# Decoder layer on eight cores: the next diagonal built before the own blocks on GpSimd, the last merges in a bank of their own, weight turns and quantising re-ordered, shorter steps in the feed-forward tail

### What does this kernel compute?

```python
# _L0_attn_ref, cut
q, k, v, z = split(x @ W_qkvz); b_gate, a = split(x @ W_ba)
q, k, v = split(silu(causal_conv(concat([q, k, v]), w)))     # 4 taps
beta = sigmoid(b_gate); g = -exp(A_log) * softplus(a + dt_bias)
def step(S, xs):                                             # for each token
    S = S * exp(g_t); pred = k_t @ S
    S = S + outer(k_t, (v_t - pred) * beta_t); o_t = q_t @ S
x1 = o * silu(z); x1 = x1 * rsqrt(mean(x1 * x1) + EPS) * (1.0 + norm_weight)
attn = x1 @ W_out
# _L0_ffn_ref: per-row scale 127 / max|x| for activations, 1 / mean|w| for weights
h = silu(bitlinear(x, w1)) * bitlinear(x, w3); y = bitlinear(h, w2)
```

### What was edited?

- GpSimd: `spread_beta` of the next step comes before `own_blocks` of this one; `own_blocks` waits for it.
- The last step's merges write bank 0 instead of bank 7, and so need not wait for the gating of the step before; the step-6 transposes of the output go to banks 2 and 7.
- The turns of the context and the weights are dealt out anew: the first group now behind `merge16`, not ahead of it; the last three behind the last `turn_out` instead of ahead of it. Of `keep_busy`, 4, 4 and 6 become 3, 4 and none. ScalarE copies group 5 behind `square_out`.
- VectorE in the last step with scores: `set_x32` ahead of `spread_rows`, `set_t32` ahead of the taps; `turn_inverse` ahead of scaling w1, `set_l16` ahead of rounding it.
- Feed-forward: `down_proj` of the second sequence has no `keep_busy` ahead of it, each product waits for its own piece of hT rather than for all three, and the output scale s2 is computed once for both sequences, behind the quantising.

```diff
@@ -213,7 +213,11 @@
 
         def out_bank(c, n):
 
-            return bank[(2 - 2 * n) if c.it == STEPS - 2 else 6 + n]
+            return bank[(2 + 5 * n) if c.it == STEPS - 2 else 6 + n]
+
+        def y_bank(b):
+
+            return bank[0 if b.it == STEPS - 1 else 7]
 
         def x_bank(b):
 
@@ -249,7 +253,7 @@
             wt_groups.append((tiles[n:n + 4], flat[:, n * P:(n + 4) * P]))
         flat = m.ctxT[:].rearrange("p k n -> p (k n)")
         ctx_group = ([(m.ctx[:, b, k * P:(k + 1) * P], P, 0) for k in range(DC) for b in range(NB)], flat)
-        WT_BANKS, WT_FREE = (3, 6, 0, 5, 3, 3, 0, 2, 3, 0), {4: 1, 5: 5, 8: 6, 9: 7}
+        WT_BANKS, WT_FREE = (3, 6, 5, 2, 3, 2, 3, 2, 3, 0), {4: 1, 6: 5, 7: 6, 8: 7}
         wt_all = [ctx_group] + wt_groups
 
         block = c.enter_context(nc.Block())
@@ -379,6 +383,8 @@
                     pool.wait_ge(blk_done, f.it)
                 if f.it >= 2:
                     pool.wait_ge(wo_scaled, f.it - 1)
+                if f.it < STEPS - 1:
+                    pool.wait_ge(diag_done, f.it + 2)
                 for q in range(NQ):
                     rows = slice(q * Q, (q + 1) * Q)
                     last = pool.tensor_tensor(own[rows].rearrange("p h n t -> p h (n t)"), AT[f.par][rows, :, rows],
@@ -422,10 +428,10 @@
                 pool.wait_ge(ul_set, NQ * (f.it + 1))
 
             def one(f, b, c, a):
+                if a is not None:
+                    spread_beta(a)
                 if f is not None:
                     own_blocks(f)
-                if a is not None:
-                    spread_beta(a)
                 if a is not None and a.it == 0:
                     mask_halves()
                 if f is not None:
@@ -554,12 +560,10 @@
                 pe.wait_ge(xm_done, XM * b.it + 1)
                 pe.wait_ge(halves, 2 * NQ)
                 pe.wait_ge(v_done, b.it + 1)
-                if b.it == STEPS - 1:
-                    pe.wait_ge(xg_done, 2 * b.it)
                 for i in range(HB):
                     for q in range(NQ):
                         rows = slice(q * Q, (q + 1) * Q)
-                        last = nc.tensor.matmul(bank[7][rows, i * BASE:(i + 1) * BASE], L16[rows, i, :], V[rows, i, 1, :],
+                        last = nc.tensor.matmul(y_bank(b)[rows, i * BASE:(i + 1) * BASE], L16[rows, i, :], V[rows, i, 1, :],
                                                 start=True, stop=True)
                 last.then_inc(u_done, 1)
 
@@ -582,7 +586,7 @@
                 for i in range(HB):
                     for q in (0, 2):
                         rows, low = slice(q * Q, (q + 1) * Q), slice((q + 1) * Q, (q + 2) * Q)
-                        last = nc.tensor.matmul(bank[7][rows, i * Q:(i + 1) * Q], X32[low, i, :], U[b.par][low, i, low],
+                        last = nc.tensor.matmul(y_bank(b)[rows, i * Q:(i + 1) * Q], X32[low, i, :], U[b.par][low, i, low],
                                                 start=True, stop=True)
                 last.then_inc(u_done, 1)
 
@@ -601,7 +605,7 @@
                 pe.wait_ge(xm_done, XM * b.it + 3)
                 pe.wait_ge(u1_set, b.it + 1)
                 for i in range(HB):
-                    last = nc.tensor.matmul(bank[7][TOP, i * 2 * Q:(i + 1) * 2 * Q], X64[LOW, i, :], U[b.par][LOW, i, LOW],
+                    last = nc.tensor.matmul(y_bank(b)[TOP, i * 2 * Q:(i + 1) * 2 * Q], X64[LOW, i, :], U[b.par][LOW, i, LOW],
                                             start=True, stop=True)
                 last.then_inc(u_done, 1)
 
@@ -612,7 +616,7 @@
                 if b.it == SUMMED - 1:
                     pe.wait_ge(ffn_chain, 1)
                 if b.it == STEPS - 1:
-                    pe.wait_ge(wt_copied, 4)
+                    pe.wait_ge(wt_copied, 3)
                 for h in range(2):
                     for kb in range(G):
                         last = nc.tensor.matmul(bank[5 + h][:, kb * T:(kb + 1) * T], U[b.par][:, h * G + kb, :], rhs[b.par][:, h * G + kb, :],
@@ -622,6 +626,8 @@
             def read_out(b):
 
                 pe.wait_ge(mt_done, b.it + 1)
+                if b.it == STEPS - 1:
+                    pe.wait_ge(xgt_copied, 2 * b.it)
                 for h in range(2):
                     pe.wait_ge(u_copied, 2 * b.it + h + 1)
                     for n in range(NB):
@@ -636,7 +642,7 @@
                 pe.wait_ge(xg_scaled, c.it + 1)
                 for n in range(NB):
                     if c.it == STEPS - 2:
-                        pe.wait_ge(*((rhs_done, 2 * STEPS), (wt_copied, 3))[n])
+                        pe.wait_ge(*((wt_copied, 4), (xg_done, 2 * (STEPS - 1)))[n])
                     elif b is not None:
                         if n == 1:
                             pe.wait_ge(u0_set, b.it + 1)
@@ -673,15 +679,15 @@
                         pe.wait_ge(ffn_chain, 4)
                         pe.wait_ge(u_copied, 2 * (STEPS - 1))
                     if n == 2:
-                        pe.wait_ge(z_done, 2 * STEPS)
-                    if n == 3:
                         pe.wait_ge(xg_done, 2 * (STEPS - 1))
                     if n == 4:
                         pe.wait_ge(ffn_chain, 6)
-                    if n == 6:
+                    if n == 5:
                         pe.wait_ge(xgt_copied, 2 * (STEPS - 1))
                     if n == 7:
                         pe.wait_ge(ffn_chain, 8)
+                    if n == 9:
+                        pe.wait_ge(u2_set, STEPS)
                     if n in WT_FREE:
                         pe.wait_ge(wt_copied, WT_FREE[n])
                     at = 0
@@ -692,14 +698,13 @@
 
             def drain(b, c):
 
-                turn_weights(0, 1)
                 merge16(b)
-                turn_weights(1, 3)
-                keep_busy(4, 2)
+                turn_weights(0, 3)
+                keep_busy(3, 7)
                 x32(b)
                 turn_weights(3, 4)
                 merge32(b)
-                keep_busy(4, 2)
+                keep_busy(4, 7)
                 x64(b)
                 turn_out(None, b, c)
                 merge64(b)
@@ -709,8 +714,6 @@
                 out_proj(c, 0)
                 turn_weights(5, 7)
                 out_proj(c, 1)
-                turn_weights(7, len(wt_all))
-                keep_busy(6, 6)
 
             def one(f, b, c, a):
                 if f is None and b is not None:
@@ -732,6 +735,9 @@
                     x32(b)
                 if c is not None:
                     turn_out(f, b, c)
+                if c is not None and c.it == STEPS - 1:
+                    turn_weights(7, len(wt_all))
+                if c is not None:
                     out_proj(c, 0)
                 if c is not None and c.it != STEPS - 3:
                     out_proj(c, 1)
@@ -883,7 +889,7 @@
                 act.wait_ge(u_done, 3 * b.it + 1)
                 for q in range(NQ):
                     rows = slice(q * Q, (q + 1) * Q)
-                    last = nc.scalar.activation(U[b.par][rows, :, q * Q + BASE:(q + 1) * Q], units(bank[7][rows], BASE), ACT.Copy)
+                    last = nc.scalar.activation(U[b.par][rows, :, q * Q + BASE:(q + 1) * Q], units(y_bank(b)[rows], BASE), ACT.Copy)
                 last.then_inc(u0_set, 1)
 
             def set_u32(b):
@@ -891,13 +897,13 @@
                 act.wait_ge(u_done, 3 * b.it + 2)
                 for q in (0, 2):
                     rows, low = slice(q * Q, (q + 1) * Q), slice((q + 1) * Q, (q + 2) * Q)
-                    last = nc.scalar.activation(U[b.par][rows, :, low], units(bank[7][rows], Q), ACT.Copy)
+                    last = nc.scalar.activation(U[b.par][rows, :, low], units(y_bank(b)[rows], Q), ACT.Copy)
                 last.then_inc(u1_set, 1)
 
             def set_u64(b):
 
                 act.wait_ge(u_done, 3 * b.it + 3)
-                nc.scalar.activation(U[b.par][0:2 * Q, :, 2 * Q:T], units(bank[7][0:2 * Q], 2 * Q), ACT.Copy).then_inc(u2_set, 1)
+                nc.scalar.activation(U[b.par][0:2 * Q, :, 2 * Q:T], units(y_bank(b)[0:2 * Q], 2 * Q), ACT.Copy).then_inc(u2_set, 1)
 
             def copy_u(b):
 
@@ -940,14 +946,13 @@
                 set_u16(b)
                 square_out(c)
                 roots(None, c)
-                copy_weights(0, 2)
+                copy_weights(0, 1)
                 set_u32(b)
-                copy_weights(2, 4)
+                copy_weights(1, 4)
                 copy_out(c)
                 set_u64(b)
                 copy_weights(4, 5)
                 copy_u(b)
-                copy_weights(5, 6)
                 square_out(b)
 
             def one(f, b, c, a):
@@ -967,9 +972,11 @@
                     square_queries(f)
                     tap0(f, 3)
                 if c is not None and c.it == STEPS - 1:
-                    copy_weights(6, len(wt_all))
+                    copy_weights(5, 7)
                 if c is not None:
                     copy_out(c)
```

(37 more changed lines are left out.)

### What does the profiler show before the change?

One profiled execution on the slowest core, in us unless ns is written; L12 is line 12 of the kernel. 1 busy time (PEld: TensorE's weight loads), 2 busy tenths in 40 slices (PEclk: granted clock), 3 DMA queues, 4 the chain that ended last, 5 costly groups with the idle time before them and its releaser, 6 DMA issues. The chain is left out here.

```text
span 310.3 us, 8561 instructions; the slowest of 8 cores (303.2 to 310.3 us)
## 1 busy us (share of the span) xinstructions
PE 278.1 (90%) x3112; PEld 225.6 (73%) x3112; DVE 228.6 (74%) x805; ACT 185.7 (60%) x519; POOL 174.4 (56%) x372
## 2 busy tenths in 40 slices
PE   7895887699999999999997999999998598998882
PEld 6685676488768777886895788778866497887761
DVE  0379678766997898889789968997898338524783
ACT  1441393846776675779578756966774418363533
POOL 7036771878297858776875978487857750000000
PEclk9798899959999999999999999999999959999999
DMA  6358004700354073308404430621001000000001
GB/s 151 111 109 224 13 1 115 229 2 0 89 186 162 3 216 107 113 12 265 159 4 111 165 108 0 210 90 47 2 0 55 16 4 3 0 0 2 0 2 34
DMA packets 20137, 24.20 MB, mean 78 GB/s; under 512 B 1696, under 2 KB 15680, under 8 KB 20096
## 3 DMA queue, kind: packets, MB, share of 16 engines
q1 hardware_dynamic: 19504, 23.47, 25.2%
q10 hardware_dynamic: 592, 0.20, 0.3%
HBM read 23.36 MB, written 0.29 MB: 76 GB/s over the span
## 5 line engine op out<-in xcount | busy, mean ns | idle before, releaser
L1045 DVE SCALAR_TENSOR_TENSOR conv<-bank,taps_w,conv 128x254 f32<-128x254 f32 (+2 forms) x192 | 76.8, 469 | 8.2 <-ACT conv L811 8.0
L469 PE MATMUL bank<-xT,w_in 128*128 128x256 f32 x256 | 66.0, 405 | 3.3 <-issue 1.6
L469 PEld LDWEIGHTS bank<-xT,w_in 128*128 128x128 f32 x256 | 49.2, 202 | 11.4 <-issue 4.5
L408 POOL TENSOR_TENSOR inv<-inv,prod 128x120 f32<-128x120 f32 (+14 forms) x120 | 46.1, 384 | 9.4
L384 POOL TENSOR_TENSOR own<-AT,half_of 32x256 f32<-32x256 f32 x32 | 28.7, 897 | 38.0 <-DVE AT L1090 29.4
L405 POOL TENSOR_TENSOR prod<-rowb,inv 128x120 f32<-128x120 f32 (+14 forms) x120 | 38.4, 320 | 16.8 <-DVE rowb L1108 0.2
L811 ACT ACTIVATE conv<-bank,taps_w 128x256 f32<-128x256 f32 x62 | 25.8, 467 | 19.1 <-PE bank L469 19.1
L654 PE MATMUL bank<-wo,xgT 128*128 128x256 f32 x128 | 30.2, 386 | 2.1 <-ACT xgT L879 2.1
L474 PE MATMUL bank<-w_in,xT 128*128 128x512 f32 x64 | 30.2, 594 | 0.0
L654 PEld LDWEIGHTS bank<-wo,xgT 128*128 128x128 f32 x128 | 23.5, 190 | 6.7 <-ACT xgT L879 3.8
L824 ACT ACTIVATE mixed<-conv 128x512 f32<-128x512 f32 x32 | 20.0, 626 | 9.0 <-DVE conv L1045 9.0
(11 more groups left out here) (201 smaller groups left out, 548.1 us busy)
## 6 DMA issues: line engine op xcount, KB each, us to landing
w_in<-L_attn_W_qkvz SPq DMA_DIRECT2D x16, 512.0 KB, 7.6
w_in<-L_attn_W_qkvz SPq DMA_DIRECT2D x16, 256.0 KB, 5.3
wo<-L_attn_W_out SPq DMA_DIRECT2D x8, 512.0 KB, 4.0
egb<-eg_scratch SPq DMA_DIRECT2D x14, 256.0 KB, 7.9
w2s<-L_ffn_w SPq DMA_DIRECT2D x1, 704.0 KB, 6.4
w1s<-L_ffn_w SPq DMA_DIRECT2D x1, 640.0 KB, 4.8
w3s<-L_ffn_w SPq DMA_DIRECT2D x1, 640.0 KB, 4.9
x_sb<-x SPq DMA_DIRECT2D x1, 256.0 KB, 3.1
```

What stands on the lines that cost most here:

```text
L408: pool.tensor_tensor(inv[:, :, r + 1:BASE], inv[:, :, r + 1:BASE], pr, ALU.subtract).then_inc(inv_step, 1)
L469: last = nc.tensor.matmul(bank[j % 2][:, i * TOK:(i + 1) * TOK], w_in[f.par][:, k, tile_of(j, i), :], xT[:, k, :], start=(k == 0), stop=(k ...
L1045: dve.scalar_tensor_tensor(out=z[:, seqs, s:T], in0=y[:, seqs, 0:T - s], scalar=taps_w[:, TAPS - 1 - s, ch:ch + 1], in1=z[:, seqs, s:T], o ...
```

### What were the times without the change?

| | |
|---|---|
| time, median of 3 runs | 311.46 us (308.73 to 311.55) |
| profiled execution | 312.01 us; span of its slowest core, core 0, 310.3 us |
| spans of cores 0 to 7 | 310.3, 305.5, 306.4, 307.6, 305.6, 303.2, 303.3, 305.5 us |
| mean granted clock of cores 0 to 7 | 0.965, 0.970, 0.970, 0.962, 0.978, 0.978, 0.978, 0.979 |
| busy on core 0 | PE 278.1, VectorE 228.6, ScalarE 185.7, GpSimd 174.4 us |

### What did the forecast say?

In the steps TensorE is busy nearly throughout; savings stand where engines wait for each other: last inversion 1.3, drain 0.9 and 0.7, tail 1.6, sum 4.5 us, less a little. Expected 306.9 us, between 303.8 and 309.6.

### What happened to the run time?

Change in run time: +0.99%.

The changed kernel takes 313.18 us (median of 13 runs, the kernel before in the same measurements 311.08 us). The ratio is 1.0099, with a 95% interval of 1.0067 to 1.0132: slower by 1%, where 306.9 us was forecast. The profiled execution took 311.52 us; the span of its slowest core is 309.8 us.

The account below looks back on a forecast made before the run.

Parts of the forecast that it names:

- The last inversion: Last inversion: quantising moved behind the last transposed inverse lets GpSimd finish and TensorE start x16 some 1.3 us sooner.
- The tail: Feed-forward tail: second down projection loses about 1.0 us of idle products and 0.6 us waiting for copies, together 1.6 us.
- the drain: After the last inversion: first merge freed from context's turns and gating, about 0.9 us; norm sooner, counted at 0.7 us.
- building the diagonal in that wait moves only slack there: I count nothing for it: In the steps: GpSimd builds the diagonal while waiting for scores before its own blocks; nothing counted.
- the clock as a possible bonus only: Ahead of the read-out: a shorter idle wait may keep the clock from falling to half, giving the range's lower end.
- side case: Last turns or before second down projection: clock falls without idle products, and quantising delays last merges; 313 us, slower 0.05.

### Why was the prediction wrong?

The forecast was 306.9 us, faster by 1.5%; measured were 313.18 us, slower by 1% (ratio 1.0099, interval 1.0067 to 1.0132). The main cause is a pair. Building the next diagonal early held VectorE up, which cost every core 2.0 us; and in the drain a wait opened in TensorE behind which its granted clock fell to half on three cores of eight, which took back the 4 us that the change had saved them.

**The savings were sized about right.** Four were counted, 4.5 us together. The last inversion was to bring 1.3 us: the interval between the last two x16 (the first merge product of a step) fell from 25.46 to 24.20 us on the cores whose clock held. The tail was to bring 1.6 us: from the first up-projection product to the end core 0 took 16.12 us before and 14.74 after, so 1.4. All together: from the last x16 but one to the end the two undisturbed cores took 85.5 and 85.6 us before, and cores 1, 4, 6 and 7 of the changed kernel 81.5 to 81.7, so about 4 us; that leaves some 1.3 to 1.4 us for the drain, where 1.6 were counted.

**Step that failed first: "building the diagonal in that wait moves only slack there: I count nothing for it".** For GpSimd this is so; the diagonal did fit in its idle time. But VectorE works in that same time. While GpSimd multiplies out the diagonal (1.90 us), a small VectorE operation whose operands all lie in SBUF stands until it ends: 1.24 us instead of 0.17 in the first step, 0.73 instead of 0.42 in each middle step. VectorE was the engine that TensorE waited for at just these places. The first long wait of TensorE, for the scores of step 0, grew by 1.08 us on every core, and each of the four middle steps by 0.24 us, 2.0 us in all. With the diagonal put back behind the own blocks, all else as changed, that wait was again the one of before (3.57 us) and so were the steps (28.35 us), and the kernel took 309.03 us, ratio 0.9964 (0.9928 to 0.9999); the mean core came down from 306.1 to 304.0 us. Moving the diagonal alone in the kernel before gave the longer waits and steps (4.64 us, 28.59 us). The Trainium skill, page "SBUF — State Buffer", section "SBUF: two separate sides", calls the port pair that VectorE and GpSimd share "an exclusive lock, not a bandwidth split", taken for the whole instruction, and names VectorE operations with two SBUF inputs or in a two-port mode as those it concerns. The rows agree: the held operations end with GpSimd's, and those beside them that read one operand from PSUM keep their 0.28 us.

**Step that failed second: the clock as a possible bonus only.** The forecast said that a shorter wait before x16 might keep the clock up, and put the chance that it falls elsewhere into the unlikely side case. At the last x16 the bonus came: the clock fell there on six cores before and on one after. But it fell in two new places. The order on VectorE let TensorE finish the last x64 (the third merge product) earlier, while the value turns, which wait for ScalarE, came no earlier: small gaps became one wait of 1.44 us, behind which the granted clock fell to half (1.2 of 2.4 GHz) on five cores of eight. These cores came to the last x16 in 25.5 to 25.6 us instead of 24.2, but where nothing else happened the 4 us saved were still theirs at the end (81.6 to 81.7 us on three of them, 81.5 on the core that had no such fall). In the drain a wait opened ahead of the second merge stage, where it was 0.42 us before: the first merge comes sooner, the transposes for the next stage do not by as much, and three idle products stand there instead of four. It was 2.05, 2.04 and 1.03 us on the three cores whose clock then fell, and 0.79 to 1.02 on the five where it did not. The three took 85.7 to 86.7 us from the last x16 but one to the end instead of 81.5 to 81.7. As the metric is the slowest of eight cores, it is enough that one core falls. With the diagonal put back and ten idle products more, five in each of these two waits, the clock held in both places on all eight cores of the profiled execution; the kernel took 305.72 us, ratio 0.9883 (0.9837 to 0.9929), and the mean core 301.0 us. In an earlier trace of the same kernel one core of the six at full clock fell in the drain all the same. The Trainium skill, page "TensorE: Matmul & The Clock Gate", section "Part 1: The HAM clock gate", gives 1.2 GHz as the idle and 2.4 GHz as the busy rate; the durations go that way (value turns 1.09 and 1.92 us, last projection 1.98 and 3.54 us).

**The 313 us of the side case came by luck.** The forecast named 313 us for a clock that falls in the last turns or before the second down projection. The second of these happened on one core: on core 5 the second down projection ran at half clock (1.57 us instead of 0.93), and the core took 82.9 us instead of 81.6 to 81.7. The slowest cores were slow for the other reasons above.

**The account, on the mean core.** Before 305.8 us, changed 306.1. The diagonal cost 2.1 us (306.1 less 304.0) and the two waits left open 3.0 us (304.0 less 301.0). In the traces the idle products bring 2.5 us from the last x16 but one to the end (84.5 to 82.0 on the mean core), and it is the wait in the drain that pays: with the diagonal alone put back five cores had fallen there and took 85.5 to 87.3 us, while the other three, which had fallen only behind the last x64, took 81.6 to 82.1. Without both, the mean core is 4.8 us faster than before. That this is close to the 4.5 us of the sum is in part chance: cores whose clock held until the tail went from 85.5 and 85.6 to between 81.4 and 82.2 us, 3.3 to 4.2 us, and the rest is that fewer cores fall at the last x16 (two instead of six), which had cost 1.2 to 2.2 us each. With the diagonal alone put back the kernel is about equal to before (0.9964); with both it is 1.2% faster.

**What stays open.** The step in the ratio for the diagonal alone is 1.35% (about 4.2 us; by the two intervals some 2.7 to 5.7), the rows give 2.0 us and the mean core 2.1. The rest sits in the slowest core (310.5 to 307.0) and so in where the clock fell; the runs do not separate it further. The changed kernel was also measured apart from the other two (the kernel before took 311.08 us beside it and 309.49 beside them), so the difference of the mean cores is less sure than the rows. The idle products were always put into both waits, so that it is the drain's that counts is read from the rows and not shown by a run. Why the clock fell on some cores and not on others with the same wait is open. The drain's new order without the changes of the last step was not tried, and neither were the idle products with the early diagonal with all cores at full clock.

### What carries over to other kernels?

Before an operation is moved into an engine's idle time, look at what the other engine that shares its SBUF ports does then, and whether someone waits for that one: here 1.9 us of "free" GpSimd time cost TensorE 1.08 us in the first step and 0.24 us in each of four middle ones. When work is reordered so that TensorE gets done earlier, ask where the time saved will be spent; gathered into one wait it can cost the clock, and five idle products in each of two such waits were worth 3 us on the mean core. Ask too whether a fall is paid for at the end: the one ahead of the last inversion's end was not, the one in the drain cost 4 to 5 us. With eight cores and the slowest as the metric, read spans and clocks of all cores: three cores ended 3.5 to 3.7 us earlier in the trace while the median rose.

### What did the runs show of the hardware that was not expected?

A VectorE operation on 128x4 numbers, 0.17 us alone, lasted 1.24 us and ended within 0.02 us of the end of a GpSimd multiplication of 128x1024; products that read PSUM were not held. The granted clock fell behind waits of TensorE of only 1.44 us, on five cores of eight in one kernel and seven of eight in the other, and stayed at full on the remaining cores with the same wait in the same place. With five idle products in that wait it fell there on none of eight. On the three cores that had this fall and no other ahead of the tail, the end came no later than on the core without it (81.6 to 81.7 us and 81.5 from the last x16 but one).
